# Scan drives in float32 on half-height array tiles, key work in one PSUM bank, and another lead-in order

## What was changed

The drives become float32 matmuls. Each batch row's du takes 64 of the array's 128 rows, one matmul per unit, the two of a pair (both batch rows) issued together into two of four banks; B and du are no longer split, so du, its transpose, B and the diagonals are smaller and the operations that made the low parts are gone. ScalarE alone copies du's transpose (VectorE for chunk 0). The keys have one bank and their steps lie further apart; the second row's start later. The second half of the gate's projection moves from the lead-in into steps 4 to 7, and its silu with it. VectorE's lead-in interleaves scans and key maxima; the drive no longer waits for all of them. VectorE makes the last product, and takes the query sums one tile later than their exponential instead of two.

```diff
-DRING, SRING, PRING, QRING = 4, 4, 3, 4
-DRIVES, ERING = 3, 4
-SUM_LAG, GATED_LAG, BACK_LAG, COPY_LAG, OUT_LAG = 2, 3, 6, 7, 8
+DRING, SRING, PRING, QRING, YRING = 4, 4, 3, 4, 4
+DRIVES, ERING = 4, 4
+SUM_LAG, GATED_LAG, BACK_LAG, COPY_LAG, OUT_LAG = 2, 3, 6, 7, 9
-PIECES = 2 * 2 * KC
+PIECES = 2 * KC
-READY_STEP, KEY_STEP = {1: 7}, {0: 1, 1: 14}
+READY_STEP, KEY_STEP = {1: 11}, {0: 1, 1: 17}
 KEY_PLAN = {
-    "pe": [("key", 0, 2), ("key", 1, 2), ("key", 2, 4), ("key", 3, 4), ("pos", 0, 5), ("pos", 1, 5), ("pos", 2, 7),
-           ("pos", 3, 7), ("ctx", 0, 9), ("ctx", 1, 9), ("ctx", 2, 10), ("ctx", 3, 10), ("mat", 0, 12), ("mat", 1, 12)]}
+    "pe": [("key", 0, 0), ("key", 1, 1), ("key", 2, 2), ("key", 3, 3), ("pos", 0, 6), ("pos", 1, 7), ("pos", 2, 8),
+           ("pos", 3, 9), ("ctx", 0, 11), ("ctx", 1, 11), ("ctx", 2, 12), ("ctx", 3, 12), ("mat", 0, 14), ("mat", 1, 15)]}
-DU_STEP, TURN_STEP, HIGH_STEP, LOW_STEP = -6, -5, -4, -4
+DU_STEP, TURN_STEP, COPY_STEP = -7, -6, -5
-        drive_ps, y_ps, out_ps, att_ps, prep_ps = [bank[0], bank[1], bank[3]], bank[2], bank[4], bank[5:7], bank[7]
+        drive_ps = [bank[0], bank[1], bank[3], bank[5]]
+        y_ps, out_ps, att_ps, prep_ps = bank[2], bank[4], bank[6], bank[7]
-        lead_ps = [bank[0], bank[1], bank[2], bank[3]]
+        gate_ps = [att_ps, out_ps]
+        lead_ps = [bank[2], bank[3], bank[5], bank[2]]
-        diag_hi, diag_lo = lb("diag_hi", [P, BC, NS, L], F32R), lb("diag_lo", [P, BC, NS, L], F32R)
+        diag, b_tok = lb("diag", [P, NS, L]), lb("b_tok", [P, NS])
-        du, du_t = lb("du", [P, 2, BC, 2, L]), lb("du_t", [P, 4, BC, P], F32R)
+        du, du_t = lb("du", [P, 2, P]), lb("du_t", [P, 4, P])
...
# GpSimd
-            def diagonals(b, g):
-                pool.wait_ge(b_lo_done, 1)
+            def diagonals(g):
+                pool.wait_ge(b_done, 1)
                 states = slice(g * GS, (g + 1) * GS)
-                for part, diag in ((b_hi, diag_hi), (b_lo, diag_lo)):
-                    ins = pool.tensor_tensor(
-                        diag[:, b, states, :], two_eyes[:, :].unsqueeze(1).to_broadcast([P, GS, L]),
-                        part[:, b, states].unsqueeze(2).to_broadcast([P, GS, L]), ALU.mult)
-                ins.then_inc(diag_first, 1)
+                pool.tensor_tensor(diag[:, states, :], two_eyes[:, :].unsqueeze(1).to_broadcast([P, GS, L]),
+                                   b_tok[:, states].unsqueeze(2).to_broadcast([P, GS, L]),
+                                   ALU.mult).then_inc(diag_done, 1)
...
# ScalarE
-            gate_exps(0)
             softplus(0)
             act.wait_ge(neg_done, 1)
             decays(0, 0)
-            du_high(0)
             decays(0, 1)
-            du_high(1)
             decays(1, 0)
+            copy_du(1)
             decays(1, 1)
+            gate_exps(0)
             softplus(1)
+            decays(2, 0)
+            decays(2, 1)
...
# VectorE
             softplus(0)
             dt_times_x(0)
-            gate_bound(0)
+            dt_times_x(1)
+            copy_du(0)
             first_row_maximum(1)
-            du_low(0)
-            dt_times_x(1)
+            scan(0)
             first_row_maximum(2)
+            scan(1)
             first_row_maximum(3)
             dve.wait_ge(km_done, KC)
             dve.tensor_scalar(nkm[:, :], km[:, :], -1.0, None, ALU.mult).then_inc(nkm_done, 1)
-            scan(0)
-            diagonals(0, 1)
-            du_low(1)
-            scan(1)
             softplus(1)
...
-                if 2 <= t < TILES + 2:
-                    query_sums(t - 2)
+                if 1 <= t < TILES + 1:
+                    query_sums(t - 1)
...
# TensorE
-            def drive(u):
-
-                d, g, b = unit(u)
-                if u < DRIVES:
-                    pe.wait_ge(km_done, KC)
-                else:
-                    pe.wait_ge(scan_done, u - DRIVES + 1)
-                if u % CHUNK == 0:
-                    pe.wait_ge(du_t_done, d + 1)
...
-                pe.matmul(to, du_t[:, d % 4, b, :], diag_hi[:, b, states, :].rearrange("p n l -> p (n l)"),
-                          start=True, stop=False)
-                pe.matmul(to, du_t[:, d % 4, b, :], diag_lo[:, b, states, :].rearrange("p n l -> p (n l)"),
-                          start=False, stop=True).then_inc(drive_full, 1)
+            def drive(q):
+
+                d, g = q // NG, q % NG
+                if q == 1:
+                    pe.wait_ge(km_done, 3)
+                    pe.wait_ge(diag_done, NG)
+                if q == 0:
+                    pe.wait_ge(diag_done, 1)
+                if BC * (q + 1) > DRIVES:
+                    pe.wait_ge(scan_done, BC * (q + 1) - DRIVES)
+                if g == 0:
+                    pe.wait_ge(du_t_done, d + 1)
+                for b in range(BC):
+                    half = slice(64 * b, 64 * b + 64)
+                    pe.matmul(drive_ps[(BC * q + b) % DRIVES][:, :], du_t[half, d % 4, :],
+                              diag[half, g * GS:(g + 1) * GS, :].rearrange("p n l -> p (n l)"),
+                              start=True, stop=True).then_inc(drive_full, 1)
...
             for s in range(UNITS + OUT_LAG):
-                if s + DRIVES < UNITS:
-                    drive(s + DRIVES)
+                if s % BC == 0 and s // BC + 2 < UNITS // BC:
+                    drive(s // BC + 2)
+                if 4 <= s < 8:
+                    if s == 4:
+                        pe.wait_ge(dt_done, 3)
+                    gate_pieces(PIECES + 2 * (s - 4), PIECES + 2 * (s - 3))
```

More of the change, by code:

```diff
@@ L48 @@
 ATT = ["ucat"] + [f"{n}.{j}" for j in range(BC) for n in KEY_USES if j > 0 or "key" not in n]
-READY_STEP, KEY_STEP = {1: 7}, {0: 1, 1: 14}
+READY_STEP, KEY_STEP = {1: 11}, {0: 1, 1: 17}
 KEY_PLAN = {
-    "act": [("ready", 0, 0), ("pos", 0, 6), ("pos", 1, 6), ("pos", 2, 8), ("pos", 3, 8), ("ctx", 0, 11)],
-    "dve": [("ready", 0, 2), ("key", 0, 3), ("key", 1, 3), ("key", 2, 5), ("key", 3, 5), ("mat", 0, 13), ("mat", 1, 13)],
+    "act": [("ready", 0, 0), ("pos", 0, 7), ("pos", 1, 8), ("pos", 2, 9), ("pos", 3, 10), ("ctx", 0, 13)],
+    "dve": [("ready", 0, 2), ("key", 0, 1), ("key", 1, 2), ("key", 2, 3), ("key", 3, 4), ("mat", 0, 15), ("mat", 1, 16)],
     "pool": [("pos", 0, 5)],
-    "pe": [("key", 0, 2), ("key", 1, 2), ("key", 2, 4), ("key", 3, 4), ("pos", 0, 5), ("pos", 1, 5), ("pos", 2, 7),
-           ("pos", 3, 7), ("ctx", 0, 9), ("ctx", 1, 9), ("ctx", 2, 10), ("ctx", 3, 10), ("mat", 0, 12), ("mat", 1, 12)]}
-DU_STEP, TURN_STEP, HIGH_STEP, LOW_STEP = -6, -5, -4, -4
+    "pe": [("key", 0, 0), ("key", 1, 1), ("key", 2, 2), ("key", 3, 3), ("pos", 0, 6), ("pos", 1, 7), ("pos", 2, 8),
+           ("pos", 3, 9), ("ctx", 0, 11), ("ctx", 1, 11), ("ctx", 2, 12), ("ctx", 3, 12), ("mat", 0, 14), ("mat", 1, 15)]}
+DU_STEP, TURN_STEP, COPY_STEP = -7, -6, -5
 def key_work(engine, step):
@@ L182, in decoder @@
         q_ps = [[bank[0], bank[1]], [bank[3], bank[4]]]
+        turn_ps_ffn = bank[5:7]
         turn_ps, ao_ps = [bank[2], bank[5]], bank[6]
@@ L232, in att_filled @@
         def att_filled(engine, name):
-            n = ATT.index(name)
-            engine.wait_ge(att_full, n + 1)
-            return att_ps[n % 2], att_free[n % 2]
+            engine.wait_ge(att_full, ATT.index(name) + 1)
+            return att_ps, att_free
         def att_read(engine, name):
-            n = ATT.index(name)
-            engine.wait_ge(att_free[n % 2], n // 2 + 1)
+            engine.wait_ge(att_free, ATT.index(name) + 1)
         c_mem = nc.dram_tensor("c_mem", (NS, BC, L), F32, kind="Internal").ap()
@@ L264, in _ @@
             for b in range(BC):
-                sp.dma_start(c_mem[:, b, :], bcn[RK + NS:64, b, 0, :]).then_inc(c_stored, 16)
+                sp.dma_start(c_mem[:, b, :], bcn[RK + NS:64, b * L:(b + 1) * L]).then_inc(c_stored, 16)
             sp.wait_ge(c_stored, 16 * BC)
@@ L351, in dt_times_x @@
                 pool.wait_ge(du_t_full, d - 1)
[L352 to L356, removed]
+                pool.tensor_tensor(du[:, d % 2, :], dt[:, d, :], xs[:, d, :], ALU.mult).then_inc(du_done, 1)
             def products(u):
@@ L375, in key_maxima @@
                     nkm[:, :].unsqueeze(2).to_broadcast([P, KC, P]), ALU.mult).then_inc(kdiag_done, 1)
-            for b, g in ((0, 0), (1, 0), (1, 1)):
-                diagonals(b, g)
-            for s in range(UNITS + 1):
+            for g in range(NG):
+                diagonals(g)
+            for s in range(UNITS):
                 for name, j, c in key_work("pool", s):
@@ L382, in _ @@
                         key_maxima(j)
+                if s >= 1:
+                    products(s - 1)
                 for d in chunk_at(s, DU_STEP):
                     dt_times_x(d)
-                if s >= 1:
-                    products(s - 1)
                 if s == CHUNK:
@@ L467, in softplus, with copy_du @@
                 act.activation(part, part, ACT.Ln, bias=1.0).then_inc(dt_log, 1)
```

(134 more changed lines are left out.)

58 lines of the change are left out of this document (17 added, 41 removed).

## The computation

```python
def mamba(h, W_in, conv_w, conv_b, W_x, W_dt, b_dt, A_log, D, W_out):   # h (16, 64, 512)
    x, gate = split(h @ W_in.T)                         # 1024 channels each
    x = silu(causal_conv4(x, conv_w) + conv_b)
    ts, Bm, Cm = map(rms, split(x @ W_x.T))             # 32, 16 and 16 wide
    dt = softplus(ts @ W_dt.T + b_dt)
    A = -exp(A_log)                                     # (1024, 16)
    def step(state, inp):                               # 64 steps
        dt_t, B_t, C_t, u_t = inp
        state = state * exp(dt_t[..., None] * A) + (dt_t * u_t)[..., None] * B_t[:, None, :]
        return state, einsum('bdn,bn->bd', state, C_t)
    y = scan(step) + x * D
    return (y * silu(gate)) @ W_out.T

def xattn(q, k, v, Wq, Wk, Wv, Wo, bo, g):              # 8 heads of 64
    qh = softmax(Wq q, axis=-2) * SCALE
    kh = softmax(Wk k, axis=-1)
    out = Wo ((kh vh^T)^T qh) + bo
    return out / norm(out) * g * 8

x = layernorm(x + mamba(x)); x = layernorm(x + xattn(x, ctx)); x = layernorm(x + ffn(x))
```

## Where the time went without the edit

| | us |
|---|---|
| median of 3 runs | 181.09 (180.34 to 182.42) |
| profiled execution, its own time | 181.78 |
| its span in the trace (slowest core) | 180.2 |
| other cores' spans | 176.2 to 179.8 |
| PE, DVE, ACT, POOL busy | 138.9, 104.3, 89.7, 71.6 |

### One profiled run, no edit

One profiled execution on the slowest core, in us unless ns is written; L12 is line 12 of the kernel. 1 busy time (PEld: TensorE's weight loads), 2 busy tenths in 40 slices (PEclk: granted clock), 3 DMA queues, 4 the chain that ended last, 5 costly groups with the idle time before them and its releaser, 6 DMA issues.

```text
span 180.2 us, 2798 instructions; the slowest of 8 cores (176.2 to 180.2 us)
## 1 busy us (share of the span) xinstructions
PE 138.9 (77%) x704; PEld 99.9 (55%) x704; DVE 104.3 (58%) x194; ACT 89.7 (50%) x248; POOL 71.6 (40%) x91
## 2 busy tenths in 40 slices
PE   0399798299559799695897997794597788999850
PEld 0398576157448556573773575361255544888730
DVE  0037727898575676879708279036997363355442
ACT  2025736189994976566558150011458645133701
POOL 6002206838675688181965528420356200000000
PEclk9999999955988999999699999999659999999998
DMA  5899803894199100000000000199999500000001
GB/s 132 224 320 357 289 17 107 238 377 127 51 347 347 74 0 0 4 4 0 0 0 0 0 4 0 51 318 336 286 332 340 238 0 0 4 0 2 0 0 58
DMA packets 5067, 22.44 MB, mean 124 GB/s; under 512 B 1563, under 2 KB 1819, under 8 KB 3900
## 3 DMA queue, kind: packets, MB, share of 16 engines
q1 hardware_dynamic: 4044, 11.15, 19.6%
q0 software_dynamic: 864, 11.01, 18.6%
q10 hardware_dynamic: 144, 0.10, 0.2%
HBM read 21.99 MB, written 0.27 MB: 124 GB/s over the span
## 4 chain that ended last, share of the span: by engine, by line
PE 48%; DVE 14%; issue 11%; ACT 10%; DMA 7%; POOL 5%; SPq 3%; DVEq 1%; ACTq 0%; POOLq 0%
PE bank L1216 7%; DMA wing<-in_w_gate_half 7%; PE bank L1001 5%; ACT decay L485 5%; DVE state L724 5%; PE bank L1065 4%; PE bank L1017 3%; PE bank L983 3%; POOL prod L365 3%; PE bank L940 3%; PE bank L1237 3%; SPq L249 3%; PE bank L1198 2%; PE bank L985 2%; PE bank L1164 2%
## 5 line engine op out<-in xcount | busy, mean ns | idle before, releaser
L365 POOL TENSOR_TENSOR prod<-state,c_all 128x512 f32<-128x512 f32 x32 | 41.4, 1310 | 24.3 <-DVE state L724 24.3
L485 ACT ACTIVATE decay<-dt,neg_a 128x126 f32<-128x126 f32 x128 | 39.5, 388 | 0.7 <-DVE dt L680 0.6
L724 DVE TENSOR_TENSOR_SCAN state<-decay,bank 128x512 f32<-128x512 f32 x32 | 38.0, 1211 | 1.4 <-PE bank L985 0.9
L983 PE MATMUL bank<-diag_hi,du_t 128*128 128x512 f32 x32 | 18.7, 584 | 13.0 <-DVE state L724 9.6
L1001 PE MATMUL bank<-ident,prod 128*128 128x128 f32 x128 | 18.4, 291 | 0.5 <-POOL prod L365 0.5
L983 PEld LDWEIGHTS bank<-diag_hi,du_t 128*128 128x128 f32 x32 | 6.9, 217 | 20.2 <-issue 19.8
L1001 PEld LDWEIGHTS bank<-ident,prod 128*128 128x128 f32 x128 | 16.2, 152 | 3.3 <-issue 2.5
L922 PE MATMUL bank<-xt,win 128*128 128x128 f32 x64 | 9.6, 320 | 7.4 <-DMA win<-in_w_x_half 7.4
L985 PE MATMUL bank<-diag_lo,du_t 128*128 128x512 f32 x32 | 14.5, 452 | 0.0
L639 DVE SCALAR_TENSOR_TENSOR xs<-bank,consts,xs 128x126 f32<-128x126 f32 (+2 forms) x24 | 6.5, 338 | 13.6 <-ACT xs L425 13.6
L403 POOL TENSOR_TENSOR eq<-xq,qr 128x512 f32<-128x512 f32 x8 | 8.3, 1042 | 13.0 <-DVE qr L833 13.0
(11 more groups left out here) (167 smaller groups left out, 276.7 us busy)
## 6 DMA issues: line engine op xcount, KB each, us to landing
gw<-in_gate_w POOLq DMA_DIRECT2D x2, 1792.0 KB, 12.4
uw<-in_up_w POOLq DMA_DIRECT2D x2, 1792.0 KB, 13.7
dw<-in_down_w POOLq DMA_DIRECT2D x2, 1792.0 KB, 22.1
win<-in_w_x_half SPq DMA_DIRECT2D x4, 512.0 KB, 8.6
wing<-in_w_gate_half SPq DMA_DIRECT2D x2, 1024.0 KB, 14.0
wout<-in_w_out SPq DMA_DIRECT2D x1, 2048.0 KB, 9.2
c_all<-c_mem SPq DMA_DIRECT2D x2, 512.0 KB, 4.3
gs_bc<-in_gate_s SPq DMA_DIRECT2D x1, 896.0 KB, 14.6
```

Of the source, the lines that this page charges most:

```text
L365: pool.tensor_tensor(prod[:, u // BC % PRING, :, b, :], state[:, u % SRING, :, :], c_all[:, g * GS:(g + 1) * GS, b, :], ALU.mult).then_inc ...
L485: ins = act.activation(decay[:, q % DRING, :, n, 1:L], dt[:, d, :].rearrange("p (b l) -> p b l", b=BC)[:, :, 1:L], ACT.Exp, scale=neg_a[:, ...
L724: dve.tensor_tensor_scan(state[:, u % SRING, :, :].rearrange("p n l -> p (n l)"), decay[:, q % DRING, b, :, :].rearrange("p n l -> p (n l) ...
L983: pe.matmul(to, du_t[:, d % 4, b, :], diag_hi[:, b, states, :].rearrange("p n l -> p (n l)"), start=True, stop=False)
```

## On the chip

The edit cost 9.7% of the run time.

The changed kernel takes 198.54 us (median of 4 runs, 198.14 to 199.18) against 180.81 us of the kernel before (180.34 to 182.42), 1.0975 times as long (95% interval 1.0884 to 1.1067). It is slower by 17.7 us, where 5 us less were forecast. In some executions a part of the cores has a lower granted clock than the rest and takes longer; where all executions of a kernel are like that, only the cores without it are compared.

A forecast was written before the change was run, and what follows sets the result against it. It took no engine as full in the scan stage, the rest being waits in loops through TensorE and ScalarE. Sum: 181.1 - 3.5 (lead-in) - 3 (du_t waits) - 1 (last product, query sums) + 2.5 (costs) = 176.1 us, range 171 to 182.

The forecast's parts named there:

- the first scan would start 4.4 us earlier, near 32 us: Lead-in: first drive waits for du_t and one diagonal instead of the key maxima, decays run undivided; 4.4 us.
- 3.5 us of this would be kept: Lead-in: of the 4.4 us, 3.5 kept, since the next scans still stand behind maxima and the second softplus.
- VectorE's 6.0 us of waits for ScalarE's copy of du_t would go: Scan stage: du_t's low half leaves VectorE, and with it its wait on ScalarE, 6.0 us in all.
- this would be worth 3 us: Scan stage: two of the five waits on ScalarE lie on the path, so 3 us won.
- The cost of a pair: TensorE drives: float32 pair 1.14 us against 0.92 before; 3.5 us more in 16, less some 1 us for halved transposes.
- The case named for the other side: Stage bound by TensorE: halves don't overlap, pair takes 1.72 us, about 186 us; slower by over 1% given 0.13.
- only 2.5 us of costs on the path: Scan stage: of dearer drives, moved gate pieces (4 us, half hidden before) and one key bank, 2.5 us lengthen the path.
- Query sums a tile earlier and the last product on VectorE: After the scans: last product and query sums a step earlier, 1 us won.

## Afterwards

### Why the prediction was wrong

The main cause of the measured outcome is the order of the waits, not the price of any operation. The pair of drives, issued at the head of an even step, waits for one scan more than the drive of that step did. In every chunk that scan is queued on VectorE behind the gated sum, which needs TensorE's sum of the step before; so VectorE first stands and waits for TensorE, and then TensorE stands and waits for VectorE (the lock, below). Put into the old kernel as a single stricter wait, with nothing else changed, this takes it from 181.27 to 197.67 us, 16.4 us, where the whole change makes 17.7. Taken out of the changed kernel it gives most of the loss back: 9.7 us with the gated sum one step later, 11.7 us with the pair one step later. A lower clock is not the cause: from the ninth scan to the last, on cores with a granted clock of 1.00, it is 52.5 us before and 63.0 after, and 52.6 and 54.6 with the one and the other step later.

- That the first scan would start 4.4 us earlier, near 32 us, was right in kind and too small: it starts 6.0 us earlier in the mean of the cores, at 29.8. The decays, which were taken to start at 29.1 as before, start at 27.1 on the slowest core. That 3.5 us of this would be kept was wrong: the seventh scan is still 4.7 us ahead of the old kernel's (47.5 and 52.1 us), the ninth is 1.7 us behind (57.1 and 55.4). In between VectorE waits 7.0 us for the sum ahead of its first gated sum, while TensorE does a pair of drives, four of the gate pieces moved in (3.5 us on the path) and the value matmuls, mostly at half clock; with six of the eight gate pieces left out the kernel took 195.7 us, 2.8 less.
- That VectorE's 6.0 us of waits for ScalarE's copy of du_t would go was right; they went. That this would be worth 3 us was not. Here the next dependence took its place: VectorE's waits in front of its gated sum rose from 14.0 to 25.5 us.
- The cost of a pair was put at 1.14 us instead of 0.92, 3.5 us more in all. The 1.14 held: it is 1.13 at full clock and 2.08 at half. The 0.92 didn't. It is four times a row of 0.23 us, which is only what a matmul adds behind another on the chain; an old unit took 0.54 us at full clock until TensorE's next matmul, 1.08 for two, and a pair now takes 1.06. The drives' busy time in the stage went from 25.6 to 22.1 us, down where it was to go up. The Trainium skill, "TensorEngine Tiling (Array Packing)", section "Key Properties", has different tiles of the array do their weight loads and matmuls in parallel. The trace agrees: two units take 1.06 us together, and one alone 1.05.
- The case named for the other side, a stage bound by TensorE because the halves don't overlap (186 us), has the right sign and the wrong reason; that the kernel got slower at all had been given 0.13. The halves do overlap, and TensorE's share of busy time in the stage fell from 84% to 76%.
- The step that failed is the one that put only 2.5 us of costs on the path. It counted TensorE's added work and took the waits between the engines as they were; in their place the runs show 10.5 us from the ninth scan to the last that go with the new order of the waits. The diff held the answer: the old drive of unit s+3 waits for scan s; the new pair of units s+4 and s+5 waits for scan s+1 at the same place in TensorE's queue, and a fourth bank doesn't help, since the second unit of the pair uses it up. The Trainium skill, "TensorE: Matmul & The Clock Gate", section "The mechanism", says that matmuls start and end in the order of the program, without reordering. The trace agrees: key matmuls that need nothing of the drives, and whose bank ScalarE had read out at 67.8 us, start at 69.8, behind the pair that waited until 68.7.
- Query sums a tile earlier and the last product on VectorE were put at 1 us won. The sums cost instead: each waits for the exponential of the tile just ahead, and the stage from the first query projection to the FFN grows from 28.8 to 31.4 us. With them put back alone the kernel took 196.3 us, 2.3 less, and the stage 29.1 us. What the last product alone does was not separated; from the last scan to the first query projection, where it stands, it is 12.1 us instead of 10.7.

What stays open: with the pair one step later the scan stage still takes 80.7 us, 8.0 more than before. Of that 5.6 is the earlier first scan alone; the last scan starts 2.4 us later than before the change. The gate pieces can be 2.2 of that, by their own run on the changed kernel; the drives, which got cheaper, none. What the single key bank has in it was not separated; the waits for its readers that TensorE's lines name come to 1.8 us in the stage on the slowest core of the changed kernel. The parts don't add up either: 16.4 us for the lock, put into the old kernel with its three banks and at a lower clock than before, and 11.7 for taking it out of the new one, which has other slack.

### What to carry to other kernels

Where two in-order queues feed each other through rings, write down for each wait which step of the other queue it asks for, and what stands ahead of that step there; here the pair of waits with the least distance set the rate, and no busy share showed it. Issuing two units behind one wait makes the first one wait for the second one's buffer, so the pair needs a later place in the queue or the consumer's order shifted with it; here these two gave back 11.7 and 9.7 us. A price read from one row of the chain is what an instruction adds behind another, not what it takes when it stands alone; here four times 0.23 us are 0.92, where two units standing alone took 1.08. A reader that is moved one step nearer to its producer to save time at the end pays in every round where the producer isn't done: here 0.2 to 0.3 us in each of eight tiles.

### What the runs showed of the hardware

A float32 matmul of 64 rows and 512 columns for one unit, two instructions in the trace, takes 1.05 us from its start to that of the next work when it stands alone, which is longer for its two instructions than the context matmuls with 128 rows, of which four take 1.72 us in a row. Two such units on the two halves of the array take 1.06 us together, so the second unit of a pair adds 0.01 us. The old form of a unit, two float32r matmuls with 128 rows, takes 0.54 us by the same measure. And at the lower level of the granted clock (1.2 GHz) the pair takes 2.08 us from its start to its end, instead of 1.13: the changed kernel had a stretch from 90 to 100 us with a mean granted clock of 0.54, in which two pairs fell, at 2.07 and 2.08 us.
